# Weighted sums of an attention step in one piece instead of two, between the step's two pairs of scores

### What does this kernel compute?

```python
scores = jnp.einsum('bhid,bhjd->bhij', q, k) / scale
scores = scores + _alibi_bias(N_HEADS, seq_len, M_SLOPE, x.dtype)[None]
attn = jax.nn.softmax(scores, axis=-1)
out = jnp.einsum('bhij,bhjd->bhid', attn, v)
...
scores = jnp.einsum('bhqd,bhkd->bhqk', q, k) * scale
scores = jnp.where(causal[None, None], scores, -jnp.inf)
att = jax.nn.softmax(scores, axis=-1)
y = jnp.einsum('bhqk,bhkd->bhqd', att, v)
...
x = x + _L0_attn_a_ref(_layernorm(x, axis=-1), ...)
x = x + _L0_ffn_ref(_layernorm(x, axis=-1), ...)
x = x + _L0_attn_b_ref(_layernorm(x, axis=-1), ...)
x = x + _L0_ffn_ref(_layernorm(x, axis=-1), ...)
```

### What was edited?

The weighted sums of a step, which were issued in two halves of their columns (but for the first key block of each query half, which was in one piece), are issued in one piece for every step. The piece stands where the first half stood: behind the next step's first pair of scores and the first half of the side items, ahead of the second pair of scores. Banks and semaphores stay as they are.

```diff
-            def weighted(t, part):
-
-
+            def weighted(t):
                 u, s = divmod(t, ns)
                 qc, kb, lo = a.steps[s]
                 b, g = divmod(u, G)
-                if kb == 0 and part == 1:
-                    return
-                cols = slice(lo, CH) if kb == 0 else (slice(lo, (lo + CH) // 2), slice((lo + CH) // 2, CH))[part]
-                if part == 0 and kb == 0 and 2 * u + qc > 0:
+                if kb == 0 and 2 * u + qc > 0:
                     pe.wait_ge(a.ot_free, 2 * u + qc)
-                if part == 0:
-                    pe.wait_ge(a.exp_done, 2 * t + 2)
+                pe.wait_ge(a.exp_done, 2 * t + 2)
                 last = s + 1 == ns or a.steps[s + 1][0] != qc
                 for h in range(HG):
                     e, pair = divmod(h, 2)
-                    mm = pe.matmul(PS[32 * h:32 * h + VW, OT_BANK, cols],
+                    mm = pe.matmul(PS[32 * h:32 * h + VW, OT_BANK, lo:CH],
                                    V[:, b, kb, (g * HG + h) * VW:(g * HG + h + 1) * VW],
-                                   PR[:, t % 2, 2 * pair + e, cols],
-                                   start=(kb == 0), stop=last and part == 1)
-                if kb == 0 or part == 1:
-                    mm.then_inc(a.pv_done, 1)
+                                   PR[:, t % 2, 2 * pair + e, lo:CH],
+                                   start=(kb == 0), stop=last)
+                mm.then_inc(a.pv_done, 1)
...
                     scores(t + 1, 0)
                 for x in todo[:cut]:
                     side(*x)
-                weighted(t, 0)
+                weighted(t)
                 if t + 1 < total:
                     scores(t + 1, 1)
                 for x in todo[cut:]:
                     side(*x)
-                weighted(t, 1)
```

### What does the profiler show before the change?

The page is one execution under the profiler, slowest core; times in us unless marked ns, Lnnn a source line. Parts: engine busy times, 40 slices in busy tenths (PEclk is TensorE's granted clock), DMA queues, the critical chain, the costliest instruction groups (busy, mean ns, idle before and its releaser), DMA issues.

```text
span 1842.0 us, 37358 instructions
## 1 busy us (share of the span) xinstructions
PE 1629.0 (88%) x15868; PEld 823.8 (45%) x15868; DVE 1241.4 (67%) x2573; ACT 964.1 (52%) x1136; POOL 247.6 (13%) x282
## 2 busy tenths in 40 slices
PE   3558799999999999999997884679999999999888
PEld 2333334444444444444434552435455455554356
DVE  3338578888888888888803773547777777777033
ACT  1300556666766666667782330045655655556543
POOL 2319981000000000000002441000000000000021
PEclk8655789999999999999997996569999999999889
DMA  8522130000000000000000112100101001000000
GB/s 163 208 100 87 53 110 30 23 23 23 23 23 23 23 24 25 26 25 2 2 2 1 69 72 97 57 8 35 41 27 40 35 31 40 31 27 2 2 18 29
DMA packets 32309, 77.42 MB, mean 42 GB/s; under 512 B 4768, under 2 KB 16304, under 8 KB 27616
## 3 DMA queue, kind: packets, MB, share of 16 engines
q1 hardware_dynamic: 29360, 65.08, 10.4%
q0 software_dynamic: 2784, 9.96, 1.7%
HBM read 55.10 MB, written 20.01 MB: 41 GB/s over the span
## 4 chain that ended last, share of the span: by engine, by line
PE 71%; DVE 11%; SPq 6%; ACT 4%; DMA 3%; issue 3%; POOL 1%; DVEq 0%; ACTq 0%; POOLq 0%
PE PS L802 24%; PE PS L777 17%; PE PS L820 14%; PE PS L760 8%; DVE MX L909 6%; PE PS L324 3%; DMA QA<-MT 2%; ACT WORK L871 2%; PE PS L834 2%; DVE WORK L591 2%; SPq L676 1%; SPq L1056 1%; ACT OT L885 1%; PE PS L309 1%; PE PS L328 1%
## 5 line engine op out<-in xcount | busy, mean ns | idle before, releaser
L909 DVE TENSOR_REDUCE MX<-PS 128x1 f32<-128x512 f32 (+3 forms) x1792 | 1039.8, 628 | 324.6 <-PE PS L760 228.4
L871 ACT ACTIVATE WORK<-PS 128x1024 f32<-128x1024 f32 (+3 forms) x896 | 827.4, 933 | 522.9 <-PE PS L760 379.4
L820 PE MATMUL PS<-KA,QA 50*128 50x512 f32 (+3 forms) x1792 | 522.3, 456 | 37.1 <-SPq L968 21.9
L802 PE MATMUL PS<-WORK,V 128*9 128x256 f32 (+4 forms) x6656 | 509.7, 379 | 13.9 <-ACT OT L885 8.8
L777 PE MATMUL PS<-QA,KA 50*128 50x512 f32 (+3 forms) x1792 | 435.6, 477 | 43.5 <-DMA QA<-MT 41.2
L777 PEld LDWEIGHTS PS<-QA,KA 50*128 50x128 f32 x1792 | 172.4, 186 | 396.2 <-issue 202.6
L820 PEld LDWEIGHTS PS<-KA,QA 50*128 50x128 f32 x1792 | 269.0, 197 | 93.3 <-DVE MX L909 65.1
L760 PE MATMUL PS<-MASK,HALVES 64*128 64x128 bf16 x2048 | 195.5, 229 | 0.0
L802 PEld LDWEIGHTS PS<-WORK,V 128*9 128x9 f32 x6656 | 98.9, 88 | 163.9 <-issue 79.1
L760 PE MATMUL PS<-DIST,HALVES 64*128 64x128 bf16 x2048 | 170.4, 229 | 0.0
L517 POOL TENSOR_TENSOR RS<-VE,HALF 128x4 f32<-128x4 f32 x32 | 32.5, 1015 | 755.1 <-DVE VE L584 755.1
(11 more groups left out here) (73 smaller groups left out, 727.8 us busy)
## 6 DMA issues: line engine op xcount, KB each, us to landing
QA<-qs SPq DMA_DIRECT2D x128, 128.0 KB
KA<-ks SPq DMA_DIRECT2D x64, 256.0 KB
qs<-SPL SPq DMA_DIRECT2D x16, 512.0 KB, 2.7
ks<-SPL SPq DMA_DIRECT2D x16, 512.0 KB, 2.7
WORK<-in_up_w POOLq DMA_DIRECT2D x9, 512.0 KB, 8.8
WORK<-in_down_w POOLq DMA_DIRECT2D x9, 512.0 KB, 4.4
X<-in_x SPq DMA_DIRECT2D x4, 512.0 KB, 6.8
QA<-MT SPq DMA_DIRECT2D x128, 8.0 KB, 1.8
```

What stands on the lines that cost most here:

```text
L802: mm = pe.matmul(PS[32 * h:32 * h + VW, OT_BANK, cols], V[:, b, kb, (g * HG + h) * VW:(g * HG + h + 1) * VW], PR[:, t % 2, 2 * pair + e, c ...
L820: mm = pe.matmul(bank_[:, 0:width], QA[rows, g, pair, qt * P:(qt + 1) * P], KA[rows, g, pair, half * CH:half * CH + width], start=True, st ...
L871: nc.scalar.activation(PR[:, t % 2, 2 * pair:2 * pair + 2, lo:CH], score_banks(n)[:, :, lo:CH], ACT.Exp).then_inc(a.exp_done, 1)
L909: nc.vector.tensor_reduce(to, bank_[:, 0:width], AX_X, ALU.max).then_inc(a.side_free, 1)
```

### What were the times without the change?

| | |
|---|---|
| median of two runs | 1845.12 us (1832.35 to 1857.89) |
| profiled execution, time | 1843.99 us |
| profiled execution, span | 1842.0 us |
| PE busy | 1629.0 us (88%) |
| DVE busy | 1241.4 us (67%) |
| ACT busy | 964.1 us (52%) |
| share of the chain that ended last: PE | 71% |
| weighted sums on that chain (L802) | 24% |
| scores for the exponentials (L777) | 17% |
| side pieces (L820) | 14% |
| diagonal terms (L760) | 8% |

### What happened to the run time?

Change in run time: +3.8%.

The changed kernel takes 1915.73 us (median of 11 runs, 1902.78 to 1930.88) against 1846.43 us (median of 10) for the kernel before in the same measurement: 1.038 times its time, 95% interval 1.033 to 1.043. It is slower by some 70 us. Times in this document are medians of all runs; the ratios and intervals leave out the few runs in which the chip was in a slower state.

A forecast was written before the change was run, and what follows sets the result against it. The prediction took TensorE to bound both attention layers: 50 us saved on the weighted sums, less 5 us for maxima banks and 5 us for the copy of the sums, is 40 us off 1845, giving 1805 us (1785 to 1830).

The forecast's parts named there:

- 5 us for the maxima banks: Both attention layers: maxima come to VectorE in a burst that three banks cover less well; 5 us of the saving lost.
- The prediction's way to a slower kernel: Attention steps: TensorE waits for a free maxima bank, 0.2 us in each of 448 steps, 90 us, giving 1885 us.
- An outcome slower by over 2%: Whole kernel: chance 0.04, against 0.55 for faster by over 2% and 0.41 for within 2%.
- TensorE as the only limit: Both attention layers: TensorE, busy 386.13 of 390 us and 467.18 of 480 us, is the limit; shortening its queue shortens the kernel.
- The 50 us saved: Weighted sums in both attention layers: 384 cut steps each save a fixed 0.13 us of TensorE's time, 50 us in all.
- The 5 us for the copy of the sums: End of each query half: TensorE's waits for the copy, behind ScalarE's last exponential, may double; 5 us lost over both layers.

### Why was the prediction wrong?

The prediction was 1805 us (1785 to 1830), faster; the kernel takes 1915.73 us, 3.8% slower.

**The main cause, missed.** TensorE computes the scores for the maxima in pieces, which go to three PSUM banks, and VectorE frees a bank by reducing its piece. With the whole sums in one place, a step of the first layer is a loop: sums 0.97 us, second pair of scores 0.56, two maxima pieces together 0.41, the reduction of the first of them on VectorE 0.70, and the last maxima piece ahead of the next sums 0.50, which may not start until that reduction frees its bank. Together with the gaps that is 3.22 us in the last step of a unit, which took 2.89 us before on average; in the fourth to sixth steps of a unit the mean went from 2.59 to 3.01 us. Issuing both old halves back to back at that place, with nothing else changed, gave the whole loss (1923.46 us). Shortening only the reductions took most of it away: with every second column reduced the changed kernel took 1833.15 us, where the kernel before with the same cut took 1811.82 us, and with every eighth column it took 1781.20 us. Moving one maxima piece behind the sums, with all work kept, gave 1866.16 us.

**The step that failed: 5 us for the maxima banks.** The prediction saw that the pieces would come in a burst, and allowed 5 us because TensorE's waits for VectorE were small and VectorE's share would only rise from 87% to 90%. Neither number prices a burst: over the whole kernel the waits of the maxima pieces' weight loads for VectorE went from 65.1 to 159.8 us, and the kernel lost 70 us. A share says how much work an engine has, not whether it arrives in time: VectorE's share in the same stretch fell to 309.74 / 390 = 79% while it became the limit, because it ran dry behind the sums and was then waited for. What would have priced it is the order of a step written out with the rule "piece k starts when piece k - 3 is reduced"; its two longest items, 0.97 us for whole sums and 0.685 us for a reduction, stood in the trace of the kernel before. The prediction's way to a slower kernel had the mechanism, a wait of 0.2 us for a free bank in each of 448 steps, 1885 us; measured was a net loss of 0.25 us a step in the first layer, and of 9.9 / 192 = 0.05 us in the second, whose pieces are narrower. An outcome slower by over 2% was given a chance of 0.04.

**The premise failed in part: TensorE as the only limit.** It was busy 386.13 of 390 us, but the records of matmuls overlap, and they cover short waits. With every second column reduced, the kernel before took 1811.82 instead of 1840.13 us, and its first layer 744.5 instead of 773.5 us. So VectorE already held up the kernel before in the first layer, and TensorE's time saved there could not have been all gain.

**The 50 us saved was put to the wrong account and did not show.** The prediction took 0.13 us a step, the difference between two halves (0.55 us each) and one whole (0.97 us), as a fixed cost of each group of matmuls. The difference was real, but sixteen matmuls of 256 columns in a row took 0.98 us and eight of 512 took 0.97 us. So the cost belongs to going from scores to sums and back. The Trainium skill says, in TensorEngine Tiling (Array Packing), Key Properties: "Changing tiling mode (not just tile) drains the TensorE". The trace agrees in so far as the sums write 32-partition column groups, the scores read 64-partition row groups, and a stay costs 0.13 us more than its columns; that the drain is the reason was not isolated. The 0.13 us may not be all of it: with every eighth column reduced, a pair of scores holds the chain for 0.43 us behind the sums and for 0.23 us behind maxima pieces.

How much of this the kernel can gain stays open. With every eighth column reduced, the second layer was 22 us shorter than in the old order with every second column (504.1 against 525.8 us), where 160 x 0.13 = 21 us were expected; but the granted clock was 0.99 against 0.97 there, worth up to 10 us (an estimate), and the reductions differ as well. The first layers of the same pair were equal (744.3 and 744.5 us), where 224 x 0.13 = 29 us were expected. The traces show two places where that gain went. In the fourth to sixth steps of a unit the last maxima piece still waited for its bank, and the steps took 2.59 us instead of 2.53. And the last steps of the two query halves took 3.15 and 3.20 us instead of 2.67 and 2.89: the next sums stand there behind the copy of bank 7, for which the weight loads waited 51.2 us over the whole kernel instead of 30.4.

**The 5 us for the copy of the sums** were of the right order but small: over the whole kernel, TensorE's waits for that copy went from 27.0 to 35.3 us at weight loads and from 8.8 to 17.2 us at matmuls (the same waits in part). Halving ScalarE's exponentials in the changed kernel gave 1879.87 us, with the steady steps unchanged at 3.05 us; how much of that gain the kernel before would have had as well is open.

### What carries over to other kernels?

When engines hand over through n buffers, write down the in-order queue of the feeding engine for one step and add up each loop "item k waits for item k - n to be consumed"; once such a loop is the longest path, a long item put into it costs its full length, however far below 100% the consumer's share lies. Two short stays of a long job among the short ones may be worth more than the switches that they cost: here the kernel with the sums split, at a cost of 0.13 us or more a step, had steps of 2.59 us in the middle of a unit where the one with whole sums had 3.01. When a saving is priced by the difference of two shapes, measure the same work back to back, to see whether the fixed cost belongs to the instruction or to the change of work around it.

### What did the runs show of the hardware?

A reduction over every second column of a PSUM bank took 0.42 us against 0.685 us for all 512 (means in the first layer), and the mean over all forms went from 628 ns to 391 ns and, with every eighth column, to 215 ns. A strided read is thus paid by the elements read, plus a fixed part: from 512 and 256 elements it is (0.685 - 0.420) / 256 = 1.04 ns an element and 0.155 us fixed. For the 64 elements of every eighth column that gives 0.22 us, and the median of these reductions was 0.224 us.

The busy time of matmuls hides waits for a bank: in the changed kernel with every second column reduced, a group of two maxima pieces, the second of which waits for its bank, shows 0.88 us in the timeline, where two pieces that start freely show 0.40 us, with no idle time of TensorE beside it. The wait is seen in the chain, and in the idle time of the weight load.
